# Splat and wavelet convolution: a new order of weight product, tile-2 sums, GELU transfers and result 0

### Which function is being tuned?

```python
# x: (4, 32, 96, 96) float32
x = x + splat(groupnorm(x))    # per 48x48 patch: out[h,w] = sum over pixels p of
                               # x[p] * opacity[p] * kt[p,h,w]; kt = separable Gaussian,
                               # translated to p; then clip to 0..1
x = x + wavelet(groupnorm(x))
def wavelet(v):                # C4 = 128 channels
    ll, ch, cv, cd = haar_dwt(v)                # 48x48 each
    t = stack([ll, ch, cv, cd]).swapaxes(-1, -2)
    t = conv2d(t, dw_w, dw_b, groups=C4, pad=1) # depthwise 3x3
    t = conv2d(t, pw_w, pw_b)                   # 1x1
    t = conv2d(t, cv_w, cv_b, pad=1)            # full 3x3
    return haar_idwt(gelu(t))
```

### What was edited?

It moves the merged weight product three chunks later (after chunk 17 of tile 2) and its low halves one tap later on VectorE. It gives the sums of tile 2 to GpSimd, which starts them when all residuals of all tiles are done. SyncE issues the transfers of the GELU results (`activations_in`) instead of ScalarE, between its other transfers in program order. ScalarE's order of GELUs, squares, first taps and high halves is new. Result 0 goes on VectorE behind the depthwise work of image 3. At the start, the turn of the last pixels of tile 0 goes between the first splats, and the high and low pixel halves are placed anew; the low halves of tile 2 go partly ahead of a sum of tile 1.

```diff
--- before.py
+++ after.py
@@ -302,12 +302,13 @@
         NEXT_TURNS = [{5: 0, 6: 1, 7: 2, 10: 3, 11: 4}, {12: 0, 13: 1, 14: 2, 16: 3, 17: 4},
                       {3: 0, 4: 1, 5: 2, 7: 3, 8: 4}, {}]
         TURN_WEIGHTS = (2, 10)
-        MERGE_WEIGHTS = (2, 14)
+        FIRST_TURNS = 4
+        MERGE_WEIGHTS = (2, 17)
         EXCHANGE = (1, 6)
 
-        HI_AFTER = {2: [(0, 0)], 3: [(0, 1), (0, 2)], 4: [(0, 3)], 5: [(0, 4)],
+        HI_AFTER = {2: [(0, 0)], 3: [(0, 1)], 5: [(0, 2)], 6: [(0, 3)], 7: [(0, 4)],
                     11: [(1, 0)], 12: [(1, 1)], 13: [(1, 2)], 15: [(1, 3)], 16: [(1, 4)]}
-        LO_AFTER = {5: [(0, 0), (0, 1), (0, 2)], 6: [(0, 3)], 7: [(0, 4)],
+        LO_AFTER = {5: [(0, 1)], 6: [(0, 2)], 7: [(0, 3)], 8: [(0, 4)],
                     12: [(1, 0)], 13: [(1, 1)], 14: [(1, 2)], 16: [(1, 3)], 17: [(1, 4)]}
         RIGHT_AFTER = 6
         LOWER_TURN = NJ * HALF // RB // 4
@@ -460,6 +461,16 @@
                     for n in range(2):
                         at = t % 2 * SUB + n * SUB // 2
                         sp.dma_start(ht[:, b % PB, at:at + SUB // 2], half_of(hp_tile(t), b, n)).then_inc(ht_in[b], 16)
+
+            def activations_in(b, pieces=range(4)):
+
+                n = quarter(b)
+                for g in pieces:
+                    sp.wait_ge(gelu_done, FREE + NC * b + (n * (g + 1) - 1) // CR + 1)
+                    if b >= 2 and g == 0:
+                        sp.wait_ge(k1_done, b - 1)
+                    sp.dma_start(piece(yp[b % 2], b)[g:P:4],
+                                 y[b % 2][:, n * g * PATCH:n * (g + 1) * PATCH]).then_inc(yp_in[b], 16)
 
             def residual_in(b):
 
@@ -507,16 +518,24 @@
             subbands(0)
             moments(0)
             subbands(1)
+            activations_in(0, range(1))
             subbands(2)
+            activations_in(0, range(1, 2))
             moments(1)
+            activations_in(0, range(2, 3))
             subbands(3)
+            activations_in(0, range(3, 4))
             residual_in(0)
             residual_in(1)
+            activations_in(1)
             low_residual_in()
-            for b in range(B):
+            activations_in(2)
+            for b in range(B - 2):
                 store(b)
-                if b + 2 < B:
-                    residual_in(b + 2)
+                residual_in(b + 2)
+            activations_in(3)
+            store(B - 2)
+            store(B - 1)
             low_store(sp, 0)
             for b in range(B):
                 sp.wait_ge(stored[b], 16)
@@ -556,7 +575,8 @@
 
             def sums(t, h0, h1):
 
-                pool.wait_ge(x1_done, 2 * (t + 1))
+                pool.wait_ge(merged, len(W_BANKS))
+                pool.wait_ge(x1_done, 2 * TILES)
                 link(row_sums(pool, t, h0, h1))
                 for b in range(PB):
                     pool.wait_ge(ht_in[b], 64)
@@ -631,6 +651,7 @@
                 pool.wait_ge(tr_done, TB * (PAIRS + 1 + b))
                 borders(tpad[:, b:b + 1], tpad_zero)
                 normalise_subbands(b)
+            sums(2, 0, PATCH)
             sums(3, 0, PATCH)
             subband_scale(1)
             normalise_subbands(2)
@@ -762,20 +783,6 @@
                             ins = act.activation(yv[:, h0:h1, c0:c1], ov_[:, h0:h1, c0:c1], ACT.Gelu,
                                                  bias=cbias[:, 3 * k + m:3 * k + m + 1], scale=cscale)
                     ins.then_inc(gelu_done, 1)
-
-            def gelu_back(b, groups):
-
-                n = quarter(b)
-                for m in groups:
-                    gelu(b, [m])
-                    for g in range(4):
-                        if not GROUPS[m][0] < n * (g + 1) <= GROUPS[m][1]:
-                            continue
-                        act.wait_ge(gelu_done, FREE + NC * b + m + 1)
-                        if b >= 2 and g == 0:
-                            act.wait_ge(k1_done, b - 1)
-                        act.dma_start(piece(yp[b % 2], b)[g:P:4],
-                                      y[b % 2][:, n * g * PATCH:n * (g + 1) * PATCH]).then_inc(yp_in[b], 16)
 
             for n in range(CH):
                 kernel_hi(n)
@@ -796,7 +803,7 @@
             normalise(1, 0)
             for m in range(TB):
                 pixels_hi(2, m)
-                if m == 1:
+                if m == 2:
                     normalise(1, 1)
             squares(1, 0)
             for g in range(2, NG):
@@ -829,24 +836,26 @@
             for g in range(2, NG):
                 clip_low(3, g)
             tap0(1)
+            gelu(0, range(1))
             squares(2, 1)
+            gelu(0, range(1, 2))
             squares(3, 0)
-            gelu_back(0, range(1))
             squares(3, 1)
-            gelu_back(0, range(1, 5))
+            gelu(0, range(2, 5))
+            depthwise_hi(1)
             normalise_subbands(2)
-            depthwise_hi(1)
+            gelu(0, range(5, NC))
             tap0(2)
-            gelu_back(0, range(5, NC))
+            gelu(1, range(1))
             normalise_subbands(3)
-            gelu_back(1, range(5))
+            gelu(1, range(1, 5))
             depthwise_hi(2)
+            gelu(1, range(5, NC))
             tap0(3)
-            gelu_back(1, range(5, NC))
-            gelu_back(2, range(5))
+            gelu(2, range(5))
             depthwise_hi(3)
-            gelu_back(2, range(5, NC))
-            gelu_back(3, range(NC))
+            gelu(2, range(5, NC))
+            gelu(3, range(NC))
             low_store(act, 1)
 
 
@@ -941,11 +950,13 @@
                 last.then_inc(merged, 1)
 
             exchange(0)
-            for m in range(TB):
+            for m in range(FIRST_TURNS):
                 turn(0, m)
             for t in range(TILES):
                 for n in range(CH):
                     splat(t, n)
+                    if t == 0 and 0 <= n - 2 < TB - FIRST_TURNS:
+                        turn(0, FIRST_TURNS + n - 2)
                     if n in NEXT_TURNS[t]:
                         turn(t + 1, NEXT_TURNS[t][n])
                     if (t, n) == EXCHANGE:
@@ -1065,10 +1076,6 @@
                 _, h0, h1 = ROW_PARTS[i]
                 dve.wait_ge(x1_done, 2 * t + i + 1)
                 link(row_sums(dve, t, h0, h1))
-                if t >= 2:
-                    dve.wait_ge(merged, len(W_BANKS))
-                    for b in range(PB):
-                        dve.wait_ge(ht_in[b], 64)
                 ins = column_sums(dve, t, h0, h1)
                 if i == 1:
                     ins.then_inc(cols_done[t], 1)
@@ -1226,6 +1233,8 @@
             dve.wait_ge(gx_done, 1)
             for n in range(CH):
                 kernel(n)
+                if n == 5:
+                    pixels_lo(0, [0])
                 if n >= LAG and LO_ON_DVE[n - LAG]:
                     kernel_lo(n - LAG)
                 for t, m in LO_AFTER.get(n, []):
@@ -1244,8 +1253,9 @@
             pixel_moments(1)
             pointwise_weights()
             residual(1, 0)
+            pixels_lo(2, range(2))
             sums(1, 0)
-            pixels_lo(2)
+            pixels_lo(2, range(2, TB))
             full_scales()
             residual(1, 1)
             pixels_lo(3, range(1))
@@ -1255,13 +1265,11 @@
             image_moments(0)
             pixels_lo(3, range(3, TB))
             residual(2, 0)
-            depthwise(0, {4: [weights_lo]})
+            depthwise(0, {5: [weights_lo]})
             last_tap(0)
             depthwise_lo(0)
             residual(2, 1)
-            sums(2, 0)
             residual(3, 0)
-            sums(2, 1)
             residual(3, 1)
             depthwise(1, {5: [lambda: image_moments(1)]})
             last_tap(1)
@@ -1269,11 +1277,10 @@
             depthwise(2, {})
             last_tap(2)
             depthwise_lo(2)
-            result(0)
             depthwise(3, {})
             last_tap(3)
             depthwise_lo(3)
-            for b in range(1, B):
+            for b in range(B):
                 result(b)
             for step, rows in enumerate(LOW):
                 low_result(step, *rows)
```

### What did one profiled run look like?

The page is one execution under the profiler, slowest core; times in us unless marked ns, Lnnn a source line. Parts: engine busy times, 40 slices in busy tenths (PEclk is TensorE's granted clock), DMA queues, the critical chain, the costliest instruction groups (busy, mean ns, idle before and its releaser), DMA issues.

```text
span 247.1 us, 3696 instructions
## 1 busy us (share of the span) xinstructions
PE 201.9 (82%) x1416; PEld 139.8 (57%) x1416; DVE 207.2 (84%) x262; ACT 129.4 (52%) x266; POOL 92.6 (37%) x69
## 2 busy tenths in 40 slices
PE   0102597899987998599999499879999899999992
PEld 0002476768865886388875266536665566666660
DVE  1798799999798974999999999989979999920825
ACT  2614696560874738741559922884339521833121
POOL 0755679750490025000002924204920393059100
PEclk9999999999997999799999799999999999999997
DMA  6980000000006044000002559969301870165434
GB/s 204 389 348 23 0 0 4 0 3 0 15 0 181 24 89 107 0 3 0 3 1 59 132 120 253 230 172 117 87 26 46 286 182 33 48 263 119 189 146 96
DMA packets 12467, 24.68 MB, mean 100 GB/s; under 512 B 6163, under 2 KB 7205, under 8 KB 11301
## 3 DMA queue, kind: packets, MB, share of 16 engines
q1 hardware_dynamic: 9188, 19.57, 28.8%
q10 hardware_dynamic: 3264, 4.93, 6.2%
HBM read 6.15 MB, written 4.72 MB: 44 GB/s over the span
## 4 chain that ended last, share of the span: by engine, by line
PE 43%; ACT 14%; issue 2%; DVE 1%; ACTq 1%; DVEq 0%
PE bank L972 33%; PE bank L912 8%; ACT bank L737 4%; ACT kt L762 3%; ACT acc L737 1%; PE bank L934 1%; ACT cst L711 1%; DVE x_sb L1189 1%; ACT u_hi L747 1%; ACT xt_u L747 1%; PE bank L939 1%; ACT xh_t L723 1%; ACT L762 1%; ACT r_sb L696 0%; ACTq L777 0%
## 5 line engine op out<-in xcount | busy, mean ns | idle before, releaser
L912 PE MATMUL bank<-kt,xt_u 128*128 128x280 f16 (+14 forms) x648 | 76.5, 278 | 1.3 <-DVE kt L1041 1.3
L912 PEld LDWEIGHTS bank<-kt,xt_u 128*128 128x128 f16 x648 | 60.3, 100 | 14.9 <-POOL kt L554 1.8
L1136 DVE SCALAR_TENSOR_TENSOR bank<-xh_t,dwc,bank 128x2304 f32<-128x2304 f32 (+2 forms) x42 | 65.3, 1592 | 1.8 <-ACT bank L737 1.1
L762 ACT ACTIVATE kt<-bank,cbias,small 128x8 f32<-128x8 f32 (+5 forms) x96 | 33.6, 436 | 50.0 <-PE bank L972 49.3
L972 PE MATMUL bank<-u_hi,cv_t 128*128 128x376 f16 (+2 forms) x216 | 53.6, 329 | 4.8 <-ACT kt L762 4.8
L972 PE MATMUL bank<-xt_u,cv_t 128*128 128x376 f16 (+2 forms) x324 | 52.5, 324 | 2.4 <-ACT kt L762 1.8
L972 PEld LDWEIGHTS bank<-xt_u,cv_t 128*128 128x128 f16 x324 | 31.6, 98 | 23.2 <-issue 3.1
L972 PE MATMUL bank<-kt,cv_t 128*128 128x376 f16 (+2 forms) x108 | 35.6, 330 | 0.0
L972 PEld LDWEIGHTS bank<-u_hi,cv_t 128*128 128x128 f16 x216 | 21.4, 99 | 19.6 <-issue 6.6
L696 ACT ACTIVATE r_sb<-bank,small 128x480 f32<-128x480 f32 (+1 forms) x20 | 12.0, 638 | 24.0 <-PE bank L912 24.0
L1136 DVE SCALAR_TENSOR_TENSOR acc<-xh_t,dwc,acc 128x2304 f32<-128x2304 f32 (+2 forms) x14 | 21.8, 1588 | 2.2 <-ACT acc L737 2.0
(11 more groups left out here) (126 smaller groups left out, 246.6 us busy)
## 6 DMA issues: line engine op xcount, KB each, us to landing
ht<-hp SPq DMA_DIRECT2D x16, 288.0 KB, 5.0
kt<-kt ACTq DMA_DIRECT2D x12, 288.0 KB, 3.9
r_sb<-x_sb SPq DMA_DIRECT2D x3, 1152.0 KB, 10.4
out_dram<-r_sb SPq DMA_DIRECT2D x3, 1152.0 KB, 4.2
x_sb<-in_x_dram SPq DMA_DIRECT2D x2, 1152.0 KB, 8.8
x_sb<-in_x_dram SPq DMA_DIRECT2D x1, 2304.0 KB, 15.3
u_hi<-in_L_conv_cv_w_dram SPq DMA_DIRECT2D x1, 576.0 KB, 11.7
x_sb<-x_sb SPq DMA_DIRECT2D x2, 288.0 KB, 6.7
```

The costliest lines, as they stand in the source:

```text
L762: ins = act.activation(yv[:, h0:h1, c0:c1], ov_[:, h0:h1, c0:c1], ACT.Gelu, bias=cbias[:, 3 * k + m:3 * k + m + 1], scale=cscale)
L912: last = pe.matmul(o[:, lo - r0:hi - r0, c0:c1], xt[:, xs, t % 2, n, :], src[:, lo - ROWS[a][0]:hi - ROWS[a][0], :], start=(first and (xs, ...
L1136: return dve.scalar_tensor_tensor(rows, tap_in(b, t)[:, g0:g1], tap_w(t), rows, ALU.mult, ALU.add)
```

### How long did it take before?

| | us |
|---|---|
| median of 3 runs | 251.97 (250.1 to 252.16) |
| profiled execution, its own time | 249.19 |
| its span | 247.1 |
| TensorE busy (PE) | 201.9 (82%) |
| VectorE busy (DVE) | 207.2 (84%) |
| ScalarE busy (ACT) | 129.4 (52%) |
| GpSimd busy (POOL) | 92.6 (37%) |

### What did the forecast say?

TensorE, VectorE and ScalarE work in lockstep from about 127 us, with VectorE setting the start of images 2 and 3 and so the end. Sum: 252 - 2 (result 0) - 1.3 (early part) = 248.7 us, range 245 to 251.5.

### Did it help?

Run time went up by 2.1%.

The changed kernel takes 254.7 us, median of 4 runs (253.51 to 254.89); the kernel before took 251.03 beside it, median of 4 (248.14 to 252.16). The ratio is 1.0214, with a 95% interval of 1.0127 to 1.0301: it is slower, and whether by 2% stays open. Against the median of all 19 the changed kernel is 1.1% slower.

A forecast was written before the change was run, and what follows sets the result against it.

The forecast's parts named there:

- The end moves with the convolution: End of the span: the convolution ends 6.9 us before it, so the end follows VectorE's start of images 2 and 3.
- The way to slower: Last 30 us: late result 0 queues GpSimd's sums, stores and image 3's transfers; last stores after low rows, 254 us; slower 0.08.
- Result 0 leaves VectorE, about 2 us: Before the last depthwise: VectorE sheds result 0's 2.62 us, less about 1 us for image 2's tap 0 awaiting GELU 5.
- The two waits of TensorE: Weight product and image 0's convolution: two 3.52 us waits go; convolution starts some 3 us earlier, image 0 ends 7 earlier.
- The wait for the moments: VectorE in image 1's depthwise: moments issued about 142.6, landing near 147, so it waits 5 us, losing most of 10 us.
- The early part, 1 to 2 us: Before 95 us: earlier pixel remainders take part of TensorE's smaller waits, 1 to 2 us.

### Why was the prediction wrong?

The forecast was 248.7 us (245 to 251.5); the kernel took 254.7. The main cause of the slowdown is the tail, what follows the start of the last GELU: 12.9 us after the change and 6.8 before. With result 0 put back ahead of the taps of image 3, and ScalarE issuing the transfers of image 3, the kernel took 248.8 us, ratio 1.002 to the kernel before; either of them alone gave 251.2 and 250.9.

- **"The end moves with the convolution": the step that failed.** The forecast left the old 6.9 us behind the convolution as they were. The convolution did end earlier (last GELU at 239.75, not 240.26), but VectorE reached the low rows, its last work, only at 246.18 (240.90 before). Two orders did this. Result 0 was last on VectorE, and GpSimd's second sums of image 1 overwrite the buffer that it reads, so they stood 21.8 us; then results and sums of images 1 and 2 alternated to 238.65. And on SyncE the transfers of image 3 stood behind a residual that waits for a store; they went out at 235.56, and VectorE waited 3.27 us more for them.
- **No slack was left, and VectorE and GpSimd slowed each other.** In the trace of the kernel before each result takes 2.6 us, each pair of sums 5.2 us, and image 3's own sums and result 4.4 us. An estimate from these rows: behind a result 0 that ends at 217.8 three pairs of sums and result 2 end near 236.1, and the low rows could start near 240.5, just in time. But result 1 and a sum of GpSimd ran at the same time and took 7.45 and 3.74 us instead of 2.62 and 2.63. That put the end of result 2 at 238.65, 2.5 us later; the 3.27 us for the transfers came on top. In the kernel before with result 0 alone late, where the same two ran at once, the tail was 9.2 us, 2.4 longer. With only the transfers given back to ScalarE it was 9.9 us, 3.1 shorter than 12.9.
- **The way to slower was named, near the right time, but given 0.08.** The forecast's strongest way to slower was that the late result 0 queues sums, stores and the transfers of image 3 into the last 30 us, for 254 us. The queue was so. The last step was not: it had the stores of results land after the low rows, and in the trace the low rows themselves are late and their store goes out last, from 247.32. So the nearness of 254 to 254.7 is in part luck.
- **"Result 0 leaves VectorE, about 2 us": mis-sized, it was about zero.** Before, result 0 ran from 187.71 to 190.24 and the taps of image 3 followed. Without it, VectorE waited 3.01 us for ScalarE's first tap and started at 190.04. With it put back, the taps started at 189.73. It fills a wait for ScalarE's first tap of image 3, which the new order puts behind the last GELU of image 1 (start 188.12, before 186.62). That GELU waits for TensorE, which took 28.82 us for the 162 matmuls of image 1 instead of 26.34, at a granted clock of 0.91 instead of 1.00 from 158 to 187 us, behind its wait of 9.95 us. The forecast had that wait and did not price the clock behind it. It took 1 us off for a later first tap at image 2 and did not count it at image 3.
- **The two waits of TensorE: right in kind, too small in size.** The wait before the weight product went from 3.52 to 1.18 us, the one in the convolution of image 0 disappeared. The convolution started 5.4 us earlier (121.39, not 126.81) and image 0 ended 10.4 us earlier, where 3 and 7 were forecast. A wait of 9.95 us before image 1 took back all but 1.1 us of it (image 1 started at 157.51, not 158.59), as the forecast had said in kind.
- **The wait for the moments: right.** Forecast issue 142.6, landing 147, wait 5 us; measured 141.77, 146.7 and 6.50 us. Of the 7.4 us by which the taps of image 1 began earlier, 0.9 us were left behind the moments. With both tail orders back and only the moments two taps later, this wait was 1.18 us, TensorE's wait 4.62 us, and the kernel took 243.0 instead of 248.8 us.
- **"The early part, 1 to 2 us": right in itself, wrong in the sum.** VectorE ended the taps of image 0 at 120.0 instead of 121.8, 1.8 us earlier. But 1.3 us were taken off the total, though the wait for the moments lies behind it; at the last GELU 0.5 us were left of everything. And the sum started from 252.0, the median of runs that spread by several us, while the rows it used are those of an execution of 249.19.

The moments could not have been mended by sending them sooner alone. With their transfer ahead of tile 2's subbands they were there at 140.25, but the time fell only from 254.7 to 253.3 us, because VectorE's small instructions then ran against GpSimd's sums: three of them took 1.23, 1.85 and 2.03 us.

### What carries over to other kernels?

Before work is moved off a busy engine, look at what the engine does right after it: if it then waits for another, the work was free. Work put last on one engine must be followed through every buffer that it releases, on the other engines and DMA queues, up to the last store. Where a consumer waits for data in the middle of independent work, moving the consumer later can be worth more than hurrying the data: here 5.8 us (248.8 to 243.0, with the tail put back) against 1.4 us (254.7 to 253.3, without).

### What did the runs show of the hardware that had not been expected?

**VectorE and GpSimd block each other.** Result 1 (two instructions) took 2.62 us before, with GpSimd standing still, and 7.45 us after the change, where GpSimd's first sums of image 2 ran at the same time; GpSimd's second instruction took 3.74 us instead of 2.63:

```profile
223.09 2.62 POOL L617 TENSOR_TENSOR hp<-kt 128x1152 f32<-128x1152 f32 x1
223.17 7.45 DVE L1185 SCALAR_TENSOR_TENSOR r_sb<-ht,r_sb 128x1152 f32<-128x1152 f32 x2 [5.37 <-POOL ht L425]
225.67 3.74 POOL L618 TENSOR_TENSOR hp<-kt 128x1152 f32<-128x1152 f32 x1
```

With the moments sent early, a TENSOR_TENSOR of 128x30 took 1.23 us beside GpSimd's sums, while the reductions with one input took 0.17 and 0.15 us as ever. The taps with one of their two tensors in a PSUM bank did not slow: in the kernel before, one of 128x2304 took 2.62 us at 137.01, beside GpSimd's sums, and 2.62 us at 164.33, where GpSimd stood still. The Trainium skill, page "SBUF — State Buffer", section "Who interferes with whom", says that a VectorE instruction with two inputs in SBUF contends with a GpSimd instruction that reads SBUF, and one with at most one such input, outside its two-port modes, does not. These rows agree with it.

**Behind the same wait, TensorE's clock came back at different times.** In the kernel before, with or without the late result 0, TensorE stood 3.52 us ahead of the weight product. The profiled run of the kernel before, by stretches (the stretch, its length, busy times and counts of TensorE, its weight loads, VectorE, ScalarE and GpSimd, then the granted clock, the DMA share and GB/s):

```profile
98.00:106.00 8.00, 4.64 (x18) 2.85 (x18) 7.55 (x4) 5.61 (x10) 0.00 (x0) 0.79 0.00 0
106.00:112.00 6.00, 6.00 (x52) 4.94 (x53) 5.93 (x7) 2.95 (x7) 0.00 (x0) 1.00 0.01 3
```

The kernel before with result 0 late:

```profile
98.00:106.00 8.00, 4.48 (x18) 2.98 (x15) 7.33 (x4) 6.04 (x11) 0.23 (x1) 0.83 0.00 0
106.00:112.00 6.00, 6.00 (x27) 4.39 (x28) 5.93 (x7) 0.28 (x1) 0.00 (x0) 0.50 0.01 3
112.00:118.00 6.00, 6.00 (x46) 4.63 (x45) 5.93 (x3) 2.79 (x6) 0.00 (x0) 0.88 0.00 0
```

After the same wait the clock is back at 1.00 (2.4 GHz) from 106 us in one run, and at 0.50 (1.2 GHz) until 112 us in the other: 27 matmuls instead of 52 in 6 us. The weight product and the splat of tile 3 then took 29.5 us (2.82 + 3.85 + 22.84) instead of 25.9 (3.62 + 2.07 + 20.23), 3.6 us more. This goes with the 19 runs of the kernel before, which lie between 246.75 and 255.27: the mean granted clock was 0.973 or more in all eight under 250 us and 0.969 or less in all ten over 252. The variants with the later weight product and its wait of about 1.2 us spread by 2.4 us at most, and in the changed kernel the clock was 1.00 from 98 to 118 us. That this wait is what spreads the times is argued from these two traces, not shown by a run. The Trainium skill, page "TensorE: Matmul & The Clock Gate", part 1 ("What's actually happening"), says that an idle TensorE falls to 1.2 GHz, which the 0.50 agrees with; which runs recover late stays open.
